# A two-layer graph kernel: more tiles read as columns, and a narrow second-layer window

### Which function is being tuned?

```python
# layer 1: relational message, summed at the destination
h = x[src]
msg = sum(h * (etype == r)[:, None] @ weight[r] for r in range(16))
x = layernorm(x + segment_sum(msg, dst))
# layer 2: message network on the edges, mean at the destination, update network
msg_in = concat([edge_attr, x[src], x[dst]])
m = silu(msg_in @ W1_msg + b1_msg) @ W2_msg + b2_msg
mean = segment_sum(m, dst) / (1e-6 + degree)
new = silu(concat([x, mean]) @ W1_upd + b1_upd) @ W2_upd + b2_upd
x = layernorm(x + new)
```

### Which lines change?

In the first layer three tiles of a chunk instead of two are picked as columns (68 picks on ScalarE and 28 on VectorE in each group); in the second, four instead of two (72 and 56). The second layer's one-hot is 16 nodes wide for each tile, so one 128x128 matrix holds all 8 tiles: one transpose and one f32 matrix product with `q_near`, into whose diagonal blocks eight small transfers put the 16 rows of `q_tab` that each tile needs. `q_tab` is f32, and its splitting into three bf16 parts is gone. The second layer's sums go to a 16-wide slice of the window at an offset read from a register. VectorE's picks add a zero from PSUM (`iota`) instead of one from SBUF, and its ring offsets are loaded for several groups at a time.

```diff
-BY_1, BY_2 = 2, 2
+BY_1, BY_2 = 3, 4
-ACT_1, DVE_1 = 44, 20
-ACT_2, DVE_2 = 36, 28
+ACT_1, DVE_1 = 68, 28
+ACT_2, DVE_2 = 72, 56
...
-    q_tab = nc.dram_tensor("q_tab", (NP, 3 * D), BF16).ap()
+    q_tab = nc.dram_tensor("q_tab", (NP, D), F32).ap()
...
+        def hot_near(t):
+            return onehot[:, t.slot, 0:T * WT]
...
-                        sp.dma_start(qwin[:, t.slot, :], q_tab[bass.ds(base, W), :])\
-                            .then_inc(e_q[t.slot], 16)
+                        _, off = nc.values_load_multi_w_load_instructions(
+                            goff_i[0:1, bass.ds(t.n * T, T)], engines=[sp.engine], min_val=0, max_val=W - WT,
+                            skip_runtime_bounds_check_because="the branch has checked them")
+                        for j in range(T):
+                            sp.dma_start(q_near[j * WT:(j + 1) * WT, t.slot, j * D:(j + 1) * D],
+                                         q_tab[bass.ds(base + off[j], WT), :]).then_inc(e_q[t.slot], 16)
...
-                        n = tiles(t) * P
-                        act.activation(oh_t[:, t.slot % 2, 0:n], oh_ps[t.slot % 2][:, 0:n], ACT.Copy)\
-                            .then_inc(e_oht, 1)
+                        act.activation(oh_t[:, t.slot % 2, :], oh_ps[t.slot % 2], ACT.Copy).then_inc(e_oht, 1)
...
-                        for e, at_ in node_values(act, t, 0, ACT_2, ACT_2 + DVE_2, HALF_AT + COLUMNS_AT):
-                            ins = act.activation(as_bytes(picked[D:P, t.place // U % 2, e:e + 1]),
+                        for e, at_ in node_values(act, t, rows_2, 0, ACT_2, ACT_2 + DVE_2, HALF_AT + COLUMNS_AT):
+                            ins = act.activation(as_bytes(picked_2[D:P, t.place // U % 2, e:e + 1]),
                                                  columns[D:P, bass.ds(at_, 4)], ACT.Copy)
...
-                        window_onehot(dve, onehot[:, t.slot, :], dloc_of(t.n)).then_inc(e_hot, 1)
+                        window_onehot(dve, hot_near(t), dloc_of(t.n), WT).then_inc(e_hot, 1)
...
-                                                    columns[D:P, bass.ds(at_, 4)], as_bytes(zero[D:P, :]),
+                                                    columns[D:P, bass.ds(at_, 4)], as_bytes(iota[D:P, 0:1]),
...
-            def split(t):
...
-                        for j in range(tiles(t)):
-                            mm = pe.transpose(oh_ps[t.slot % 2][:, j * P:(j + 1) * P], hot_half(t, j),
-                                              ident_bf[:, :])
-                        mm.then_inc(e_tr, 1)
+                        pe.transpose(oh_ps[t.slot % 2], hot_near(t), ident[:, :]).then_inc(e_tr, 1)
...
-                        for j in range(tiles(t)):
-                            o = pre[t.slot % 2][:, j * D:(j + 1) * D]
-                            for k in range(3):
-                                mm = pe.matmul(o, oh_t[:, t.slot % 2, j * P:(j + 1) * P],
-                                               qwin[:, t.slot, k * D:(k + 1) * D], start=False,
-                                               stop=(not by_engine_2(t) and j == tiles(t) - 1 and k == 2))
+                        n = tiles(t) * D
+                        mm = pe.matmul(pre[t.slot % 2][:, 0:n], oh_t[:, t.slot % 2, :], q_near[:, t.slot, 0:n],
+                                       start=False, stop=not by_engine_2(t))
...
-                        segment_sums(seg[t.slot % 2], r[:, t.slot, :, :], D1, onehot[:, t.slot, :], tiles(t))\
-                            .then_inc(e_seg, 1)
+                        _, at_ = nc.values_load_multi_w_load_instructions(
+                            goff_i[0:1, bass.ds(t.n * T, T)], engines=[pe.engine], min_val=0, max_val=W - WT,
+                            skip_runtime_bounds_check_because="the branch has checked them")
+                        ps = seg[t.slot % 2][0:D1, 0:W]
+                        pe.matmul(ps, zero_bf[0:1, 0:D1], zero_bf[0:1, 0:W], start=True, stop=False)
+                        for j in range(tiles(t)):
+                            mm = pe.matmul(ps[:, bass.ds(at_[j], WT)], r[:, t.slot, j, :],
+                                           hot_near(t)[:, j * WT:(j + 1) * WT], start=False,
+                                           stop=(j == tiles(t) - 1))
+                        mm.then_inc(e_seg, 1)
```

More of the change, by code:

```diff
@@ L112, in gnn_kernel @@
         tabs = columns[:, :].bitcast(F32)
-        lists = sb("lists", [P, max(NT, U * BY_ENGINE * P, NG * (H + 2) + 256)], I32)
+        lists = sb("lists", [P, max(NT, U * BY_1 * P, NG * (H + 2) + 256)], I32)
         fits_i = sb("fits_i", [1, 1], I32)
@@ L130, in gnn_kernel @@
         apart = sb("apart", [P, 2, T, 2 * D])
-        picked = sb("picked", [P, 2, BY_ENGINE * P])
+        picked_1 = sb("picked_1", [D, 2, BY_1 * P])
         xs = sb("xs", [D1, 2 * P])
         p_st = sb("p_st", [P, 2, D])
-        q_f = sb("q_f", [P, 2, D])
-        q_st = sb("q_st", [P, 2, 3, D], BF16)
+        q_st = sb("q_st", [P, 2, D])
         sq = sb("sq", [P, D])
@@ L146, in gnn_kernel @@
         ident = sb("ident", [P, P])
-        ident_bf = sb("ident_bf", [P, P], BF16)
         w_st = sb("w_st", [P, HR, D])
@@ L162, in gnn_kernel @@
         ea = agg_1[:, 2080:2080 + U * GE // 2].rearrange("p (u e) -> p u e", u=U)
-        oh_t = agg_1[:, 4128:4128 + GE].bitcast(BF16).rearrange("p (u e) -> p u e", u=2)
-        q_gat = agg_1[:, 5152:5152 + 768].bitcast(BF16).rearrange("p (t k f) -> p t k f", t=T, k=3)
+        oh_t = agg_1[:, 4128:4128 + 2 * P].rearrange("p (u e) -> p u e", u=2)
+        q_near = agg_1[:, 4384:4384 + U * T * D].rearrange("p (u f) -> p u f", u=U)
+        q_gat = agg_1[:, 5152:5152 + T * D].rearrange("p (t f) -> p t f", t=T)
         by_rel = agg_1[:, 5920:5920 + R * D].rearrange("p (r f) -> p r f", r=R)
@@ L175, in gnn_kernel @@
         roff_i = lists[32:33, 0:NG * H]
+        goff_i = lists[96:97, 0:NT]
         base_i = lists[32:33, NG * H:NG * (H + 1)]
         eoff_i = lists[32:33, NG * (H + 1):NG * (H + 2)]
-        rows_i = lists[D:D1, 0:U * BY_ENGINE * P].rearrange("p (u e) -> p u e", u=U)
+        rows_1 = lists[D:D1, 0:U * BY_1 * P].rearrange("p (u e) -> p u e", u=U)
         zero_bf = lists[32:33, NG * (H + 2):NG * (H + 2) + 256].bitcast(BF16)
@@ L193, in gnn_kernel @@
         g_off = tb_f
-        tb_c, d_1, t_off = spare(NT), spare(NT), spare(NT)
+        tb_c, t_off = spare(NT), spare(NT)
+        d_1 = dloc[:, :]
         part, part_hi, low, lim, up = (spare(NG * H) for _ in range(5))
@@ L199, in gnn_kernel @@
         onehot_1 = onehot[:, :, :].rearrange("p u e -> p (u e)")
-        hot_bf = onehot_1.bitcast(BF16)
         apart_1 = apart[:, :, :, :].rearrange("p s t f -> p (s t f)")
@@ L205, in gnn_kernel @@
         row_i = onehot_1[0:ROWS, NT:NT + BY_ENGINE * P].bitcast(I32)
-        row_at = [picked[0:ROWS, k, :].bitcast(I32) for k in range(2)]
-        qwin = apart_1[:, 0:384].bitcast(BF16).rearrange("p (u f) -> p u f", u=U)
+        row_at = [onehot_1[0:ROWS, NT + (k + 1) * BY_ENGINE * P:][:, 0:BY_ENGINE * P].bitcast(I32) for k in range(2)]
+        rows_2 = onehot[D:D1, :, GE - BY_2 * P:].bitcast(I32)
         pre_u = apart_1[:, 384:384 + 2 * D].rearrange("p (b f) -> p b f", b=2)
+        picked_2 = apart_1[:, 1024:1024 + 2 * BY_2 * P].rearrange("p (s e) -> p s e", s=2)
         fin = apart_1[:, 512:512 + 2 * D].rearrange("p (b f) -> p b f", b=2)
@@ L219, in gnn_kernel @@
         mid_ps, p_ps = bank[6], bank[7]
-        oh_ps = [bank[6][:, :].bitcast(BF16), bank[7][:, :].bitcast(BF16)]
+        oh_ps = [bank[6][:, 0:P], bank[7][:, 0:P]]
         s_src0 = sem("s_src0")
@@ L230, in gnn_kernel @@
         s_eye = sem("s_eye")
-        s_eye_bf = sem("s_eye_bf")
         s_iota = sem("s_iota")
@@ L269, in gnn_kernel @@
         m_read = sem("m_read")
-        m_split = sem("m_split")
-        m_clear = sem("m_clear")
+        m_q = sem("m_q")
         m_p = sem("m_p")
@@ L332, in gnn_kernel @@
         N_RSTD = 5
-        N_SUM = 4
+        N_SUM = 2
         MIDDLE = 8
@@ L368, in gnn_kernel, with node_values @@
         LOADS_2 = max((NG - 1) // LAP * LAP // U + 1, NC - 2)
-        def node_values(eng, t, before, count, of, first_at):
-            start = BY_ENGINE * P - U * of + t.slot * of + before
+        def node_values(eng, t, rows, before, count, of, first_at):
+            start = t.slot * of + before
             for first in range(start, start + count, LOADED):
@@ L374, in node_values @@
                 _, at_ = nc.values_load_multi_w_load_instructions(
-                    rows_i[0:1, t.place // U, first:first + n], engines=[eng.engine], min_val=first_at,
+                    rows[0:1, t.place // U, first:first + n], engines=[eng.engine], min_val=first_at,
                     max_val=first_at + 4 * (N - 1), skip_runtime_bounds_check_because="they are places of nodes")
@@ L383, in dloc_of, with window_onehot @@
             return dloc[:, bass.ds(n * T, T)]
-        def window_onehot(eng, out_ap, d_ap):
```

(109 more changed lines are left out.)

### What did one profiled run look like?

How to read it: one execution, slowest core, us unless ns; L and a number is a source line. 1 busy time by engine, 2 the same in 40 slices (tenths; PEclk the granted TensorE clock), 3 DMA queues, 4 the chain that set the end, 5 groups by cost and what they waited for, 6 DMA issues and landing times.

```text
span 3763.5 us, 82805 instructions
## 1 busy us (share of the span) xinstructions
PE 2333.9 (62%) x16915; PEld 1928.4 (51%) x16916; DVE 2259.5 (60%) x12473; ACT 2229.8 (59%) x16665; POOL 2810.3 (75%) x2950
## 2 busy tenths in 40 slices
PE   3656665655666767566656566656666666656565
PEld 2444444434444444344456565656556565656564
DVE  7666676666666666666555555555555555555553
ACT  5455555555555555555266666666667676766664
POOL 7777777777777777777477777777777777777775
PEclk8676666767666667676677777777877777878787
DMA  4111111111111111111122222222222222222221
GB/s 98 31 31 32 32 31 32 31 32 32 31 32 32 31 32 31 32 32 32 27 69 62 62 63 64 60 66 59 66 60 66 59 63 62 67 59 62 62 63 38
DMA packets 194101, 181.09 MB, mean 48 GB/s; under 512 B 120684, under 2 KB 120944, under 8 KB 193520
## 3 DMA queue, kind: packets, MB, share of 16 engines
q0 software_dynamic: 93952, 96.39, 13.5%
q1 hardware_dynamic: 99488, 78.61, 7.8%
q10 hardware_dynamic: 144, 0.80, 0.1%
HBM read 164.25 MB, written 11.34 MB: 47 GB/s over the span
## 4 chain that ended last, share of the span: by engine, by line
POOL 67%; issue 25%; DVE 3%; DMA 2%; DVEq 1%; SPq 1%; PE 1%; POOLq 1%; ACT 0%; ACTq 0%
POOL gat L540 67%; DVE apart L859 1%; DMA gat<-x_rows,idx 1%; SPq L423 1%; DVE picked L937 1%; DVEq L374 0%; DVE agg L966 0%; DMA gat<-p_tab,idx 0%; DVEq L956 0%; PE bank L1153 0%; POOLq L61 0%; POOLq L553 0%; PE bank L1218 0%; DMA row_tab<-picked 0%; POOLq L554 0%
## 5 line engine op out<-in xcount | busy, mean ns | idle before, releaser
L540 POOL DMA_INDIRECT gat<-p_tab,idx x1467 | 1412.1, 963 | 479.3 <-issue 445.3
L540 POOL DMA_INDIRECT gat<-x_rows,idx x1437 | 1356.1, 944 | 438.5 <-issue 426.4
L632 ACT ACTIVATE picked<-columns 64x4 uint8 x8448 | 838.3, 189 | 145.1 <-issue 140.5
L678 ACT ACTIVATE picked<-columns 64x4 uint8 x6912 | 682.5, 186 | 14.3 <-issue 8.1
L1218 PE MATMUL bank<-onehot,apart 128*128 128x128 f32 x3126 | 639.7, 368 | 0.0
L1218 PEld LDWEIGHTS bank<-onehot,apart 128*128 128x128 f32 x3126 | 546.5, 263 | 130.2 <-issue 130.2
L1153 PE MATMUL bank<-agg,w_st 128*64 128x256 f32 x784 | 280.4, 536 | 363.5 <-DVE agg L966 363.5
L1138 PE MATMUL bank<-onehot,agg 128*65 128x128 f32 x3126 | 423.2, 293 | 132.7 <-ACT agg L684 132.4
L1063 DVE TENSOR_TENSOR picked<-columns,zero 64x4 uint8<-64x4 uint8 x5376 | 451.4, 174 | 59.7 <-issue 35.1
L966 DVE TENSOR_TENSOR agg<-bank,agg 128x512 f32 x392 | 271.3, 692 | 315.0 <-PE bank L1218 161.0
L1138 PEld LDWEIGHTS bank<-onehot,agg 128*65 128x65 f32 x3126 | 377.4, 150 | 144.8 <-ACT agg L684 143.5
(11 more groups left out here) (144 smaller groups left out, 2752.3 us busy)
## 6 DMA issues: line engine op xcount, KB each, us to landing
agg<-edge_t SPq DMA_DIRECT2D x196, 256.0 KB, 2.8
gat<-p_tab,idx POOLq DMA_INDIRECT x1467
gat<-x_rows,idx POOLq DMA_INDIRECT x1437, 2.5
apart<-q_tab SPq DMA_DIRECT2D x196, 48.0 KB, 2.4
q_tab<-q_st SPq DMA_DIRECT2D x49, 96.0 KB
p_tab<-p_st SPq DMA_DIRECT2D x49, 64.0 KB
columns<-x_t SPq DMA_DIRECT2D x1, 3125.0 KB, 26.7
new_x<-apart SPq DMA_DIRECT2D x48, 64.0 KB
```

The costliest lines, as they stand in the source:

```text
L540: pool.indirect_dma_start(to, None, table, bass.IndirectOffsetOnAxis(ap=index, axis=0))\
L632: ins = act.activation(as_bytes(picked[0:D, t.place // U % 2, e:e + 1]), columns[0:D, bass.ds(at_, 4)], ACT.Copy)
L678: ins = act.activation(as_bytes(picked[D:P, t.place // U % 2, e:e + 1]), columns[D:P, bass.ds(at_, 4)], ACT.Copy)
```

### How long did it take before?

| | |
|---|---|
| time, median of 3 (lowest to highest) | 3766.29 us (3763.7 to 3773.26) |
| profiled execution: time / span | 3765.38 / 3763.5 us |
| GpSimd (POOL) busy | 2810.3 us, 75% |
| TensorE (PE) busy / its weight loads | 2333.9 us, 62% / 1928.4 us, 51% |
| VectorE (DVE) busy | 2259.5 us, 60% |
| ScalarE (ACT) busy | 2229.8 us, 59% |
| chain that ended last | POOL 67%, issue 25%, DVE 3%, DMA 2% |

### What was expected?

GpSimd's gathers were taken as the limit before the change, staying so in the first layer, with ScalarE taking over in the second: 3766 - 59 + 58 + 38 = 3803 us, range 3725 to 3880 us.

### Faster or slower?

The edit cost 3.2% of the run time.

The changed kernel takes 3888.76 us (median of 4, 3886.59 to 3894.11) against 3769.04 us before in the same comparison: ratio 1.0321, 95% interval 1.0302 to 1.0339. It is slower, and the time lies above the forecast range.

What follows compares the result with a forecast made beforehand.

Steps and rivals of the forecast that it cites:

- The first layer: First layer: 30 gathers a chunk become 29, GpSimd stays the limit; 47 chunks x 1.25 us = 59 us saved.
- The direction and the mechanism in the second layer: Second layer: ScalarE takes over from GpSimd as limit; 1.2 us too much a chunk, 58 us more.
- +96 us forecast: Second layer: 58 us for ScalarE's overfull chunks plus 38 us for the first load of places before picks.
- the fit of the added picks into ScalarE's idle time: Second layer, a chunk: 14.2 us of picks against 2.9 us given back and 10.1 us idle, leaving 1.2 us too much.
- ScalarE's busy time a chunk: Second layer: 36 more picks a group add 14.2 us a chunk; the shorter one-hot copy gives 2.9 us back.
- 10.1 us were taken as fillable: Second layer: ScalarE's idle time ahead of the one-hot copy and the Silu, (51.8 + 213.8) / 26.25 us a chunk.
- exposed loads: Second layer: first load of places before ScalarE's picks, 0.2 us a group exposed behind the short copy, 38 us in all.
- The way to the other side: Second layer: picks under 98.7 ns or shrinking waits fit ScalarE under GpSimd's 35.5 us a chunk: 3585 us; faster 0.27 overall.
- Its nine transfers a group: Second layer: SyncE issues nine transfers a group instead of two; taken to be hidden, no time added.
- most of its one-hot work: VectorE, like TensorE, loses most of its one-hot and bf16 work, but is not the limit; no time counted.
- TensorE's relief: TensorE loses most of its one-hot and bf16 work, but is not the limit; no time counted.

### Why was the prediction wrong, and where it was right?

The main cause: four columns a chunk in the second layer put 72 picks of 98.4 ns on ScalarE in every group, 28.3 us a chunk, and with its other work and the waits inside its own sequence it needs 42.4 us a chunk where GpSimd, the limit before, needed 38.0 us and would now need 35.0 us (28 x 1.25). With half of ScalarE's picks left out the changed kernel takes 3652.56 us instead of 3888.76 us; with half of VectorE's left out, 3880.35 us. The narrow window is not the cause: with it, and two columns a chunk in the second layer, the kernel takes 3683.33 us.

- **The first layer was right.** It was said that GpSimd stays the limit and that one gather fewer in 47 chunks saves 59 us. The second layer's first gather came 53.5 us earlier.
- **The direction and the mechanism in the second layer were right.** It was said that ScalarE takes over from GpSimd and that this eats the first layer's gain. It does.
- **The size was wrong: +96 us forecast, +175.5 us measured.** The step that failed is the fit of the added picks into ScalarE's idle time. ScalarE's busy time a chunk was well forecast: 664.5 / 26.3 = 25.3 us before, plus 14.2 for picks and minus 2.9 for the shorter copy, 36.6 us; measured 860.1 / 23.6 = 36.4 us. Of its 12.8 us of idle time, 10.1 us were taken as fillable, and with 0.8 us for exposed loads 3.5 us should have remained. 5.9 us remained; the 2.4 us between them are in four places:
  - the wait before the copy of the one-hot was counted as 2.0 us of room, but 28.6 / 23.6 = 1.2 us of waiting stays. That copy needs TensorE's transpose, which needs VectorE's one-hot, which VectorE makes once a chunk only after the node update's first step, and that needs ScalarE's own `xs`. A chain through one's own output is not room.
  - the two waits for TensorE in the node update (before the copy `L622` and the square `L606`) were taken as fixed at 2.3 us a chunk, and went to 70.2 / 23.6 = 3.0 us. The granted clock in this stretch fell from 0.78 to 0.63 of full speed, a mix of the 1.2 and 2.4 GHz levels with more of the lower, while TensorE's count of matmuls fell from 6352 to 3153; the product at the end of that chain took 421 ns instead of 369. The changed kernel's own trace has the same two waits at both levels: 0.78 and 2.06 us from 3834.6 to 3837.8 us, at a granted clock of 0.50, and 0.53 and 1.20 us from 3854.7 to 3856.8 us, at 1.00. So the clock accounts for these waits. It fell with the narrow window and not with the columns: with two columns in the narrow layer it is 0.64. Why it fell was not tried; that TensorE had less work is the likely reason and not a shown one.
  - the load of places before the picks costs 31.6 / 23.6 = 1.3 us, where 0.2 us from before and 0.8 us more were allowed. It costs 0.80 us once a chunk, in the group whose short copy had itself waited; in the other groups much or all of it is hidden.
  - 5.9 / 23.6 = 0.2 us ahead of the Silu stayed, which had been counted as room too.
- **The steady rate overstates the layer.** 48 chunks at 4.4 us more would be 211 us; the layer grew by 175.5. The four groups of the last chunk have no picks, and ScalarE goes through them at some 4 us a group, since their gathers have long been made; before, their 32 gathers took 40 us. That is about 24 of the 35 us; where the rest comes from was not followed. Had the forecast had the right rate, it would have missed by these 35 us in the other direction.
- **The way to the other side, picks that go out faster in long blocks, did not open.** 72 picks took 7.08 us, 98.3 ns each, where 36 had taken 3.55 us, 98.6 ns each.
- **SyncE was rightly left out.** Its nine transfers a group are hidden: with two columns in the same narrow layer the kernel takes 3683.33 us, and GpSimd is back to back.
- **VectorE was rightly held not to be the limit, but it was not relieved.** It was said to lose most of its one-hot work. Its picks doubled, and it is busy 613 us in 1000 where it was busy 541 us. It is the next limit: with half of ScalarE's picks left out a chunk takes 37.4 us and not GpSimd's 35.0 us, and ScalarE waits 246.9 us in 1000 for VectorE.
- **TensorE's relief brought nothing while GpSimd was the limit.** With two columns the narrow layer takes 1856.7 us against 1882.7 us of the old one, 26 us less; 1467 gathers that each take 944 ns instead of 963 ns come to 28 us. The long gathers of the kernel before stood beside VectorE's picks, so this gain goes with the picks' zero from PSUM more likely than with TensorE (the last section says what is known of it).
- **What the change passed over is its own third column.** 56 and 40 picks a group, three columns, take 3623.16 us. There GpSimd (36.2 us a chunk) and ScalarE are level.

The reload of ScalarE's function tables is a fixed part of its chunk: two of 1.283 us, 2.6 us in all. The Trainium skill, page "ScalarE: Activation LUTs", section "What ACT_TABLE_LOAD costs", gives about 1283 ns for the load and a drain of about 1380 ns beside it. The trace agrees on the load (1283 ns) and shows no such drain here: the load of 1.28 us at 2526.55 us starts 0.10 us after the instruction ahead of it has ended, and the next instruction starts at 2527.85 us.

### What carries over to other kernels?

Work moved from the limiting engine to one with idle time is worth its full size only until the receiver is full, and beyond that it costs its own full size: here the third column gave 60 us, and the fourth took 266 us, 6.2 us a chunk where its 64 picks on ScalarE come to 6.3 us. Before counting idle time as room, follow what each wait waits for: where that leads back to the engine's own output, the wait stays however much is added. And look at the granted clock after TensorE has been relieved: here it fell from 0.78 to 0.63, and a short chain that ScalarE waits for took 3.0 us a chunk instead of 2.3 us.

### What did the runs show of the hardware that was not expected?

- A load of 16 values into VectorE's registers that starts at byte 216 of a group's list stood 2.85 us; starting at byte 224 it stood 0.34 us. In the kernel this is 4615.56 us against 3623.16 us, where the two differ only in 54 and 42 picks against 56 and 40. All loads of places in the quick kernels start at a multiple of 16 bytes; which boundary counts was not tried further.
- A gather in the second layer takes 964 ns with the old window and 943 ns with the narrow one, for rows of the same size; the first layer's take 944 ns in both kernels. From 2500 to 3500 us of the kernel before, 87 of the 790 gathers took more than 0.96 us, up to 1.50 us, and 83 of these 87 ran for the most part beside VectorE's picks; none was lengthened in the last chunk, which has no picks. In the narrow layer with two columns the longest took 1.00 us. The change also lets VectorE's picks add their zero from PSUM instead of SBUF, which may be the cause; but in the first layer, where the picks of the kernel before read SBUF too, no gather was lengthened. It was not tried by itself.
- The granted clock in the second layer (2500 to 3500 us) is 0.78 before and 0.62 to 0.65 in the changed kernel and the five experiments other than the 54 and 42 split (0.60 there), whether GpSimd or ScalarE is the limit.
